# Second attention of an eight-core transformer block: another order of key tiles, denominators, value products and output products

**Trace summary.** One profiled execution on the slowest core, in us unless ns is written; L12 is line 12 of the kernel. 1 busy time (PEld: TensorE's weight loads), 2 busy tenths in 40 slices (PEclk: granted clock), 3 DMA queues, 4 the chain that ended last, 5 costly groups with the idle time before them and its releaser, 6 DMA issues.

```text
span 217.9 us, 4694 instructions; the slowest of 8 cores (215.3 to 217.9 us)
## 1 busy us (share of the span) xinstructions
PE 200.5 (92%) x1776; PEld 128.0 (59%) x1776; DVE 136.3 (63%) x297; ACT 124.1 (57%) x218; POOL 100.8 (46%) x149
## 2 busy tenths in 40 slices
PE   6889999999989889989889999999999999999994
PEld 6655554243443344538866757567767676576883
DVE  3698999648987766305648646474655748345851
ACT  2238969576776748872666655353535555445080
POOL 7262853999940002911620092744536281911270
PEclk9999999579999999999999999999999999999999
DMA  6999500000010000000000002443526161600001
GB/s 130 288 241 291 207 8 0 5 0 0 0 39 0 3 0 3 0 5 5 0 0 0 3 0 19 32 31 20 34 17 42 12 42 10 45 1 3 2 2 48
DMA packets 8933, 8.64 MB, mean 40 GB/s; under 512 B 1104, under 2 KB 7248, under 8 KB 8784
## 3 DMA queue, kind: packets, MB, share of 16 engines
q1 hardware_dynamic: 8912, 8.35, 22.6%
HBM read 6.31 MB, written 0.26 MB: 30 GB/s over the span
## 4 chain that ended last, share of the span: by engine, by line
PE 41%; issue 19%; POOL 18%; DVE 9%; ACT 7%; DMA 3%; SPq 1%; ACTq 0%; POOLq 0%; DVEq 0%
POOL a_probs L609 7%; POOL a_probs L601 6%; PE bank L734 5%; PE bank L790 5%; PE bank L780 4%; POOL a_probs L593 4%; DMA x_all<-in_x_all 3%; PE bank L869 2%; ACT a_probs L1214 2%; PE bank L982 2%; PE bank L724 2%; PE bank L676 2%; DVE a_neg_max L1434 2%; PE bank L1019 1%; PE bank L892 1%
## 5 line engine op out<-in xcount | busy, mean ns | idle before, releaser
L1434 DVE TENSOR_REDUCE a_neg_max<-bank 128x1 f32<-128x512 f32 x64 | 40.8, 685 | 10.7 <-PE bank L734 10.7
L1214 ACT ACTIVATE a_probs<-bank 128x1024 f32<-128x1024 f32 x32 | 32.5, 1026 | 15.3 <-PE bank L780 15.0
L1279 ACT ACTIVATE a_probs<-bank 128x1024 f32<-128x1024 f32 (+1 forms) x24 | 22.0, 952 | 20.7 <-PE bank L982 20.0
L593 POOL TENSOR_SCALAR_AFFINE_SELECT a_probs<-a_probs 128x256 f32<-128x256 f32 (+1 forms) x24 | 11.2, 484 | 45.6 <-ACT a_probs L1279 45.6
L564 POOL TENSOR_TENSOR f_rstd<-f_var,minus_half 128x2 f32<-128x2 f32 x8 | 5.5, 703 | 39.3 <-DVE f_var L1478 39.3
L1552 DVE TENSOR_REDUCE a_neg_max<-bank 128x2 f32<-128x768 f32 (+1 forms) x16 | 17.5, 1092 | 8.4 <-PE bank L950 8.4
L993 PE MATMUL bank<-a_probs,x_all 128*64 128x512 f32 (+3 forms) x128 | 20.8, 445 | 0.0
L790 PE MATMUL bank<-a_probs,a_v_stack 128*32 128x512 f32 x128 | 18.7, 632 | 0.8 <-ACT a_probs L1214 0.8
L1264 ACT ACTIVATE b_q<-bank,later_consts 128x512 fp32r<-128x512 f32 x10 | 6.9, 688 | 14.4 <-PE bank L916 14.2
L609 POOL TENSOR_TENSOR a_probs<-a_probs 128x512 f32<-128x512 f32 (+1 forms) x14 | 14.1, 1008 | 1.1
L982 PE MATMUL bank<-b_k,b_k 64*128 64x256 f32 (+2 forms) x88 | 14.0, 321 | 0.0
(11 more groups left out here) (203 smaller groups left out, 492.4 us busy)
## 6 DMA issues: line engine op xcount, KB each, us to landing
x_all<-in_x_all SPq DMA_DIRECT2D x3, 512.0 KB, 8.5
a_probs<-b_recip_den SPq DMA_DIRECT2D x48, 32.0 KB, 3.4
b_raw<-in_wqk_b SPq DMA_DIRECT2D x1, 1024.0 KB, 16.4
wide_consts<-in_wide SPq DMA_DIRECT2D x1, 704.0 KB, 11.6
x_all<-in_x_all SPq DMA_DIRECT2D x2, 256.0 KB, 2.7
fc_q<-in_fc_q SPq DMA_DIRECT2D x2, 256.0 KB, 12.0
b_raw<-in_wv_b SPq DMA_DIRECT2D x1, 512.0 KB, 11.9
b_wo<-in_wo SPq DMA_DIRECT2D x1, 512.0 KB, 12.5
```

The lines of the kernel that those rows point to most:

```text
L593: last = nc.gpsimd.affine_select(out=to, in_=to, compare_op=ALU.is_ge, fill=0.0, base=0, pattern=[[0, 4 // len(blocks)], [1, P]], channel_ ...
L1214: nc.scalar.activation(PR[kt][:, a:a + HALF + 1:HALF, :], score_slot(n), ACT.Exp, scale=SCALE_A).then_inc(exp_done, 1)
L1279: nc.scalar.activation(to, src, ACT.Exp, scale=SCALE_B).then_inc(b_exp, 1)
L1434: nc.vector.tensor_reduce(NMW[g % 2][:, qt, 32 * p:32 * p + 1], pM[n % 3][:], AX.X, ALU.max, negate=True)\
```

**Timings so far.**

- time, median of 3 runs: 219.1 us (218.56 to 219.35)
- the profiled execution's own time: 219.61 us
- its span on the profiled core (core 6, the slowest): 217.9 us
- spans of the eight cores: 215.3 to 217.9 us
- TensorE busy: 200.5 us (92%)
- TensorE weight loads busy: 128.0 us (59%)
- VectorE busy: 136.3 us (63%)
- ScalarE busy: 124.1 us (57%)
- GpSimd busy: 100.8 us (46%)
- granted TensorE clock, mean of the profiled core: 0.984
- chain that ended last: TensorE, issue, GpSimd: 41%, 19%, 18%

**Task.**

```python
def _L0_attn_b_ref(residual, Wq, Wk, Wv, Wo, bq, bk, bv, bo):   # residual: layernorm(x), (8, 512, 128)
    # 16 heads of 64
    q = einsum('bsd,hda->bhsa', residual, Wq) + bq
    k = einsum('bsd,hda->bhsa', residual, Wk) + bk
    v = einsum('bsd,hda->bhsa', residual, Wv) + bv
    scores = einsum('bhsa,bhta->bhst', q, k) / sqrt(64)
    masked = where(tril, scores, -100000.0)
    pattern = softmax(masked, axis=-1)
    z = einsum('bhst,bhta->bsha', pattern, v)
    return einsum('bsha,had->bsd', z, Wo) + bo
```

**Change tried.** In every round key tile 1 is scored first, into bL, and key tile 0 second, into bS, with a part of the next pair's maximum scores in between; tiles 2 and 3 follow into bL instead of bS. The probabilities of tiles 0 and 1 get two buffers, the attention output Z three. The denominators are summed one round later, the output product comes three rounds after its pair instead of two, and the four value products stand together at the end of the round. The turned maxima and the denominators move to banks 2 and 3. In the second half of the causal mask products only the last 64 of the 128 columns are computed. In rounds 0, 1 and 2, which have no output product now, 5, 3 and 3 `keep_busy` products stand in its place. VectorE, ScalarE and GpSimd run their parts in the matching order.

```diff
-        P0, P1, P2, DS = PR[0][:, 0:2, :], PR[0][:, 2:4, 0:N - P], PR[1][:, 0:2, :], PR[1][:, 2:4, 0:N - P]
-        Z = [PR[2][:, r, :] for r in R]
+        P01 = [PR[0], PR[3]]
+        P0, P1 = [p[:, 0:2, :] for p in P01], [p[:, 2:4, 0:N - P] for p in P01]
+        P2, DS = PR[1][:, 0:2, :], PR[1][:, 2:4, 0:N - P]
+        Z = [PR[2][:, 0, :], PR[2][:, 1, :], OT[:]]
...
-        bM, bS, bL, bO, bZ, bT, bD = BANKS[:, 0:2, :], BANKS[:, 2:4, :], BANKS[:, 6:8, :], bank[4], bank[5], bank[6], bank[7]
+        bM, bS, bL, bO, bZ, bT, bD = BANKS[:, 0:2, :], BANKS[:, 2:4, :], BANKS[:, 6:8, :], bank[4], bank[5], bank[2], bank[3]
...
@@ GpSimd
             for i in range(NP):
                 mask_probs(i, 0)
+                mask_probs(i, 1)
                 if i < NP - 1:
                     den_first(i)
-                mask_probs(i, 1)
-                if i < NP - 1:
                     den_rest(i)
...
@@ TensorE, smax_unit
                         if part == 0:
-                            where = to[:, h, :].rearrange("p (a n) -> p a n", n=P)[:, 0:TT:TT - 1, :]
+                            where = to[:, h, :].rearrange("p (a n) -> p a n", n=P)[:, 0:TT:TT - 1, half * DB:]
...
@@ TensorE, scores_b
-                if part == 0:
+                if part == 1:
                     pe.wait_ge(b_lo, 2 * i + 2)
                     pe.wait_ge(max_in, i + 1)
                     wait(pe, b_exp, 3 * i)
-                elif part == 1:
-                    wait(pe, recip_done, i)
+                elif part == 0:
+                    wait(pe, recip_done, i - 1)
                 else:
                     pe.wait_ge(b_exp, 3 * i + 1)
-                to = bL if part == 1 else bS
+                to = bS if part == 0 else bL
...
@@ TensorE, denominators
                 pe.wait_ge(den_step, 3 * i + 3)
+                if i + 1 < NP:
+                    pe.wait_ge(b_exp, 3 * i + 5)
...
@@ TensorE, the rounds
                 if nxt:
                     smax_unit(i + 1, 0)
-                scores_b(i, 0)
                 scores_b(i, 1)
-                if not nxt:
-                    spread(i - 1)
+                scores_b(i, 0, range(0, 2))
                 if nxt:
                     smax_unit(i + 1, 1)
+                scores_b(i, 0, range(2, 4))
                 scores_b(i, 2)
                 if nxt:
                     smax_unit(i + 1, 2)
-                pv_b(i, 0)
-                if i > 1:
-                    out_product(i - 2)
+                if i > 0:
+                    denominators(i - 1)
+                if i > 2:
+                    out_product(i - 3)
+                else:
+                    pe.wait_ge(F.v_copied, F.count(0, 1, 2 * TU))
+                    keep_busy((5, 3, 3)[i], bO)
                 if nxt:
                     turn_max_b(i + 1)
                 if ahead:
                     project_b(i + 2, 0)
                     project_b(i + 2, 1)
-                pv_b(i, 1)
-                pv_b(i, 2)
-                pv_b(i, 3)
-                denominators(i)
+                pv_b(i, 0)
+                if not nxt:
+                    spread(i - 1)
+                for kt in range(1, TT):
+                    pv_b(i, kt)
+            out_product(NP - 3)
+            denominators(NP - 1)
             out_product(NP - 2)
...
@@ ScalarE
             for i in range(NP):
+                exp_b(i, 1)
                 exp_b(i, 0)
-                exp_b(i, 1)
                 if i > 0:
                     copy_z(i - 1)
                 exp_b(i, 2)
+                if i + 1 < NP:
+                    max_rows(i + 1)
                 if i + 2 < NP:
                     high_b(i + 2, 0)
                     high_b(i + 2, 1)
-                if i + 1 < NP:
-                    max_rows(i + 1)
...
@@ VectorE
                 nxt = i + 1 < NP
+                if nxt:
+                    reduce_b(i + 1, 0)
+                    reduce_b(i + 1, 1)
+                    reduce_b(i + 1, 2)
                 if i > 0:
                     recip_den(i - 1)
-                if nxt:
-                    reduce_b(i + 1, 0)
-                if i > 1:
-                    normalize_z(i - 2)
-                if nxt:
-                    reduce_b(i + 1, 1)
-                    reduce_b(i + 1, 2)
                 if i + 2 < NP:
                     low_b(i + 2, 0)
                     low_b(i + 2, 1)
+                if i > 1:
+                    normalize_z(i - 2)
```

More of the change, by code:

```diff
@@ L397, in spread_bank @@
         def spread_bank(i, c=0):
-            return bM[:, 0, :] if i == NP - 2 else (bT, bS[:, 0, :])[c]
+            return bM[:, 0, :] if i == NP - 2 else (bL, bS)[c][:, 0, :]
         def out_bank(i, c=0):
@@ L590, in mask_probs @@
                 pool.wait_ge(b_exp, 3 * i + part + 2)
-                blocks = [PR[0][:, :, 0:P]] if part == 0 else                     [P2[:, h, :].rearrange("p (a n) -> p a n", n=P)[:, 0:TT:TT - 1, :] for h in R]
+                blocks = [P01[i % 2][:, :, 0:P]] if part == 0 else                     [P2[:, h, :].rearrange("p (a n) -> p a n", n=P)[:, 0:TT:TT - 1, :] for h in R]
                 for to in blocks:
@@ L600, in den_first @@
                 wait(pool, den_done, i)
-                nc.gpsimd.tensor_tensor(DS, P0[:, :, P:N], P1, ALU.add).then_inc(den_step, 1)
+                nc.gpsimd.tensor_tensor(DS, P0[i % 2][:, :, P:N], P1[i % 2], ALU.add).then_inc(den_step, 1)
             def den_rest(i):
@@ L945, in smax_unit @@
                         if part == 0:
-                            where = to[:, h, :].rearrange("p (a n) -> p a n", n=P)[:, 0:TT:TT - 1, :]
-                            last = nc.tensor.matmul(where, TRI[row, half, 0:P], TRI[row, half, P:].rearrange("p (a n) -> p a n", n=P),
+                            where = to[:, h, :].rearrange("p (a n) -> p a n", n=P)[:, 0:TT:TT - 1, half * DB:]
+                            above = TRI[row, half, P:].rearrange("p (a n) -> p a n", n=P)[:, :, half * DB:]
+                            last = nc.tensor.matmul(where, TRI[row, half, 0:P], above,
                                                     start=False, stop=(half == 1), skip_group_check=True)
                         else:
-                            last = nc.tensor.matmul(to[:, h, qt * P:(qt + 1) * P], TRI[row, half, 0:P], TRI[row, half, P:2 * P],
+                            last = nc.tensor.matmul(to[:, h, qt * P + half * DB:(qt + 1) * P], TRI[row, half, 0:P],
+                                                    TRI[row, half, P + half * DB:2 * P],
                                                     start=False, stop=(half == 1), skip_group_check=True)
@@ L960, in turn_max_b, with scores_b @@
                 last.then_inc(nm_turned, 1)
-            def scores_b(i, part):
+            def scores_b(i, part, steps=range(4)):
                 r = i % 3
-                if part == 0:
+                if part == 1:
                     pe.wait_ge(b_lo, 2 * i + 2)
@@ L976, in scores_b @@
                     keys = slice(kt * P, (kt + 1) * P)
-                    for step, (k, q) in enumerate(((KH, QH), (KH, QL), (KL, QH), (None, None))):
+                    for step in steps:
+                        k, q = ((KH, QH), (KH, QL), (KL, QH), (None, None))[step]
                         for h in R:
@@ L983, in scores_b @@
                                                     stop=(step == 3), skip_group_check=True)
-                last.then_inc(st_filled, 1)
+                if 3 in steps:
+                    last.then_inc(st_filled, 1)
             def pv_b(i, kt):
@@ L990, in pv_b @@
                 for h in R:
-                    probs = (P0[:, h, :], P1[:, h, :], P2[:, h, 0:2 * P], P2[:, h, 3 * P:N])[kt]
+                    probs = (P0[i % 2][:, h, :], P1[i % 2][:, h, :], P2[:, h, 0:2 * P], P2[:, h, 3 * P:N])[kt]
                     v = VB[:, kt, (2 * i + h) * DB:(2 * i + h + 1) * DB]
@@ L999, in denominators @@
                 pe.wait_ge(den_step, 3 * i + 3)
+                if i + 1 < NP:
+                    pe.wait_ge(b_exp, 3 * i + 5)
                 for h in R:
                     for t in range(TT):
-                        sums = P0[:, h, 0:P] if t == 0 else DS[:, h, (t - 1) * P:t * P]
+                        sums = P0[i % 2][:, h, 0:P] if t == 0 else DS[:, h, (t - 1) * P:t * P]
                         last = nc.tensor.matmul(bD[32 * t:32 * t + 32, 0:P], GATHER[:, h, :], sums,
@@ L1017, in out_product @@
                 for t in tiles:
-                    last = nc.tensor.matmul(to[:, t * P:(t + 1) * P], Z[i % 2][:, t * P:(t + 1) * P], WO[:, i, :],
+                    last = nc.tensor.matmul(to[:, t * P:(t + 1) * P], Z[i % 3][:, t * P:(t + 1) * P], WO[:, i, :],
                                             start=(t == 0 and i == 0 or c > 0 and t == c), stop=(i == NP - 1),
@@ L1273, in exp_b @@
             def exp_b(i, part):
-                act.wait_ge(st_filled, 3 * i + part + 1)
-                if part == 0:
```

(18 more changed lines are left out.)

**Estimate beforehand.** TensorE was taken to bound the second attention's rounds, busy 10.09 of 10.20 us. From 219.1 us, 3.4 saved and 1.6 added gave 217.3, rather a little less: 217.1 us predicted, range 215.2 to 219.1.

**Outcome.** Change in run time: -0.67%.

The changed kernel takes 217.99 us (median of 7 runs, 217.18 to 218.76), the kernel before 219.35 us in the same comparison (median of 7). The ratio is 0.9933, with a 95% interval of 0.9904 to 0.9962: faster by 0.8 to 2.1 us. Each ratio here is formed from the fast runs alone and so is not the quotient of the medians given beside it. The profiled execution took 217.74 us and spans 216.0 us on core 7, the slowest.

A forecast was written before the change was run, and what follows sets the result against it.

The forecast's parts named there:

- the main reason: Second attention: TensorE bounds the rounds; scoring tile 1 first removes the wait of tiles 2 and 3 for the first exponential.
- the lost break: Value products, no longer broken in two: time rather a little less than the sum of 217.3 us; 217.1 us predicted.
- Masks: Causal mask products of the second attention: narrower ones save 0.05 to 0.1 us a round, 0.6 us in all.
- Denominators ahead of round 7: Before the last round: their 0.70 us wait for GpSimd goes, since the sums come a round later.
- The wait in the steady rounds: TensorE before scores of tiles 2 and 3: closing it saves 0.3 us a round, seven times, 2.1 us.
- a small wait before the value products: TensorE, each round: its closing is included in the 0.3 us a round, 2.1 us in all.
- The added cost: Rounds 0 to 2, fillers and a wait: about 1.0 us in round 0, 0.3 each in 1 and 2; together 1.6.
- the work moved to the end: Third output product and last sums: only move to the end, where TensorE has other work until VectorE is through.
- The forecast against slower: Second maximum part too close behind VectorE's reduction, plus later denominators: 0.3 us wait each a round, time 221 us.

**Why the prediction was right, and where it was off.**

The prediction forecast 217.1 us from 219.1, a gain of 2.0 us; the measured gain is 1.4 us by the medians and 0.8 to 2.1 us by the interval, and the stage that the change touches got shorter by 1.06 us, from 86.86 to 85.80 us. The way and the main reason were right. The gain was taken too large, and several terms of the sum lie elsewhere than it said.

**Main cause.** TensorE bounds the rounds, and in each of the first seven it stood about 0.3 us ahead of the scores of key tiles 2 and 3, until ScalarE had taken the first exponential out of their banks (0.40 us from mask group to scores, now 0.09 us to the next work, and no slow first pair). Scoring tile 1 first, into the banks that are needed again, closes that wait: with the old order put back and all else kept, the stage took 87.47 us instead of 85.80, and the kernel 1.0021 of the time before instead of 0.9933. That is 1.67 us, more than the whole gain. About 0.36 us of it came in round 7, where the kernel before had other work in the gap and did not wait, so against the kernel before the order is worth an estimated 1.3 us. The order can't do it alone: on the kernel before, by itself, it gave 87.00 us against 86.86, because the wait then moved to the last part of the maximum scores, behind VectorE's reciprocal, normalization and reduction. By the trace the later denominators, which let VectorE reduce first, are what makes it pay; the order and the later denominators without the rest were not run.

**The second cause.** In a steady round the order is only half of the gain. With the old order put back the round took 10.07 us, 0.17 us less than the 10.24 before; the order adds 0.16. About 0.14 us of the other half come from the four value products in one piece, 2.31 us instead of 1.01 and 1.44. With the product of tile 0 moved out of that piece again, ahead of the transposes of the maxima, the round took 10.48 us, 0.57 us more, of which 0.28 us were a new wait for VectorE. The prediction left only 0.2 us in all for the lost break; 0.14 us in each of seven rounds is 1.0 us.

**Masks.** The prediction gave them 0.6 us in all. With the masks wide again the stage took 86.35 us, 0.55 us more. The size was right, the reason only in part: of 0.08 us a round, 0.03 us are shorter groups, and 0.05 us come because the first group ends sooner, so that the reduction starts sooner for which the second maximum part waits.

**Denominators ahead of round 7.** The 0.70 us wait for GpSimd was to go, and the trace shows none there.

**The wait in the steady rounds, the step that was sized too high.** It was put at 0.3 us in each of seven rounds, 2.1 us, together with a small wait before the value products. The old wait was as long as read: 0.39 us behind the masks when it is put back, and a slow pair (0.23 us where 0.12 is needed), about 0.4 us in all. But closing it by a split of tile 0 around a maximum part has a price that the sum left out: a slow pair behind the split (0.32 us in place of 0.24), a start 0.05 us late, and a maximum part that takes 0.29 us where it took 0.18. That is 0.24 us, and leaves about the measured 0.16. In round 0 the maximum part takes 0.17 us, and there the order is worth 0.33 us. That the steady rounds still came near the forecast, 9.91 us from 10.24 where the waits and the masks together asked for 0.35 to 0.4 us less, is in part luck: the value products in one piece made up for what the order fell short. The shares of the order and of the masks overlap, too, since 0.05 us of the masks count only where the maximum part waits.

**The added cost, near in size and in another place.** The prediction charged 1.0 us to round 0 and 0.3 us each to rounds 1 and 2, and took the work moved to the end to be free. If rounds 0 to 6 had each won the 0.33 us of a steady round and the 0.70 us ahead of round 7 had come on top, the stage would be 3.0 us shorter; it is 1.06 us shorter, so about 1.9 us were lost, an estimate from the table of rounds. Round 0 was charged too much. It became 0.10 us shorter, as its denominators (0.57 us) left it, which the sum did not count; round 1 became 0.08 us longer. The end was charged too little: rounds 6, 7 and the tail now hold one output product (1.09 us) and one set of denominators (0.57 us) more, and take 0.45 us more in spite of what they win. The moved product is in part free, as predicted: VectorE's last sums end only 0.2 to 0.9 us before the denominators that need them, so without the product TensorE could have been faster by no more than that. This is read from the traces and was not tried. The fillers have no share in the cost: without them rounds 0 to 2 took 0.02 us more each. What rounds 0 and 1 lose is work taken away from ahead of the transposes of the maxima, which start 1.6 us after the last maximum part with and without denominators in between, and in the kernel before with a value product in between.

**The forecast against slower.** A reduction too late for the second maximum part was named as the way to 221 us, at 0.3 us a round. It is late, by 0.05 us a round, or 0.16 us if the slower maximum part is put down to that wait. That is likely, as round 0 has neither, and was not tried by itself.

**What to carry to other kernels.**

- Where one engine is bound, read its timeline from start to start: a wait of 0.3 us a round hardly showed as idle in the busy time (10.09 of 10.20 us), and showed in the distance from one group to the next and in a slow first product.
- A reorder that frees a bank sooner can move the wait to the next engine in line. Here the order of the tiles was worth 1.67 us inside the whole change and nothing alone; test such parts both ways, taken out of the new kernel and put alone into the old. And price the new wait too: of 0.4 us closed in a steady round, 0.24 us came back in three other places.
- Work put off by a round leaves holes in the first rounds and a pile behind the last. With 8 rounds that took back an estimated 1.9 us, more than the 1.06 us which were left as gain.

**What was not expected of the hardware.**

Here a narrower product paid more through its end than through its columns: halving the columns of a mask group's second half shortened the distance to the next product by 0.01 to 0.02 us, but moved the start of the VectorE reduction that reads the bank by 0.05 us (0.43 to 0.38 us after the group's start). Both together made the stage 0.55 us shorter over 8 rounds.

The later denominators also bring the reciprocal later, and with it the DMA that spreads it. Timeline of VectorE in rounds 6 and 7 of the changed kernel, core 7; the reciprocal of pair 5, the normalization that needs its spread copy, and the last sums:

```profile
185.01 0.95 DVE L1575 RECIPROCAL b_recip_den<-bank 128x128 f32<-128x128 f32 x1
...
194.44 0.69 DVE L1610 TENSOR_TENSOR a_o_t<-a_o_t,a_probs 128x512 f32<-128x512 f32 x1 [1.51 <-DMA a_probs<-b_recip_den]
...
196.10 1.15 DVE L1588 TENSOR_TENSOR a_probs<-a_probs 128x512 f32<-128x512 f32 x2
```

The normalization starts 8.5 us after the reciprocal ended. VectorE waits 1.51 us for the DMA, and the last sums (to 197.25 us) end just before TensorE's last denominators start at 197.56 us. In the run without fillers the wait was 1.94 us on one core; there TensorE's last denominators waited for the sums, and the tail took 21.68 us in place of 21.42. On a core of the same run where the wait was 1.39 us the tail took 21.42 us. That the DMA is the cause of that spread was only read from the trace and not tried by itself.
